# Expert weights picked beside the attention, and the last half batch summed in two banks

## The diff under test

In the first body, the second half's experts are picked at step 7 and weighted at step 8 instead of steps 9 and 12. TensorE turns the weights behind step 12 instead of step 13, and VectorE copies them out at its step 11 instead of 13. In the last half batch, each down matmul of 512 columns becomes two of 256, into two banks (DB and SC0); for the last chunk the first bank's columns are finished ahead of the second's. ScalarE then squares each bank's columns straight from PSUM, and TensorE sums the squares by a product with a column of ones. VectorE copies one bank out and adds the epsilon, ScalarE copies the other bank, and the turns run beside the power of GpSimd.

```diff
@@ gpsimd, end
-            ffn_pow(NB - 1, 1)
+            pool.wait_ge(last_means, 1)
+            power(frs[:, TPH:NT], ms_f[:, TPH:NT], TPH).then_inc(pow4, 1)
@@ tensor
             def down(f, k, first):
+                if f == NB - 1 and k >= NC:
+                    return down_by_columns(f, k)
...
+            def down_by_columns(f, k):
+                c, r, w, q = k % NC, rows(k % NC), chunk(k % NC), k % RING
+                final = c == NC - 1
+                if c == 0:
+                    pe.wait_ge(fo_ev, NH * f + 1)
+                    pe.wait_ge(out_ready, NH * f)
+                pe.wait_ge(hi_ready, f * STEPS + k + 1)
+
+                def terms(n, upper):
+                    cols = LAST_COLUMNS[n]
+                    if upper:
+                        nc.tensor.matmul(last_bank(n)[:, cols], Wd_h[0:r, w, :], H_h[0:r, q, cols], start=c == 0, stop=False)
+                        nc.tensor.matmul(last_bank(n)[:, cols], Wd_l[0:r, w, :], H_h[0:r, q, cols], start=False, stop=False)
+                    else:
+                        return nc.tensor.matmul(last_bank(n)[:, cols], Wd_h[0:r, w, :], H_l[0:r, q, cols], start=False, stop=final)
+
+                terms(0, True)
+                if not final:
+                    terms(1, True)
+                    pe.wait_ge(lo_ready, f * STEPS + k + 1)
+                    terms(0, False)
+                    terms(1, False).then_inc(d_ps, 1)
+                else:
+                    pe.wait_ge(last_lower, 1)
+                    terms(0, False).then_inc(last_columns, 1)
+                    terms(1, True)
+                    terms(1, False).then_inc(last_columns, 1)
@@ tensor, body
-                    if k == at + 7 and first:
+                    if k == at + 6 and first:
                         weightsT(f, 1)
@@ tensor, end
             for t in range(TPH):
-                pe.wait_ge(last_evacuated, t // 2 + 1)
+                pe.wait_ge(last_squared, t // 2 + 1)
+                last = nc.tensor.matmul(GB[2][:, t:t + 1], Y[:, t, :], ones[:, 0:1], start=True, stop=True)
+            last.then_inc(last_sums, 1)
+            for t in range(TPH):
+                pe.wait_ge(last_copied, 1) if t // 2 == 0 else pe.wait_ge(fo_ev, NH * NB)
                 last = nc.tensor.transpose(GB[t // 2][:, t * P:(t + 1) * P], OF[:, 1, t * P:(t + 1) * P], ident[:, :])
-                last.then_inc(fT_ps, 1) if t % 2 == 1 else None
+                last.then_inc(last_turned, 1) if t % 2 == 1 else None
@@ scalar, end
-            act.wait_ge(d_ps, NB * STEPS)
-            for q in range(2):
-                c = slice(2 * q * P, 2 * (q + 1) * P)
-                nc.scalar.activation(OF[:, 1, c], DB[:, c], ACT.Copy).then_inc(last_evacuated, 1)
-            for t in range(TPH):
-                act.wait_ge(fT_ps, NH * (NB - 1) + 2 + t // 2)
-                i, c = TPH + t, slice(t * P, (t + 1) * P)
-                last = squares_of(Y[:, i, :], GB[t // 2][:, c], ms_f[:, i:i + 1])
-            last.then_inc(f_squared, 1)
+            for n in range(2):
+                act.wait_ge(last_columns, n + 1)
+                nc.scalar.activation(Y[:, 2 * n:2 * n + 2, :].rearrange("p t d -> p (t d)"), last_bank(n)[:, LAST_COLUMNS[n]],
+                                     ACT.Square, scale=ROOT).then_inc(last_squared, 1)
+            nc.scalar.activation(OF[:, 1, LAST_COLUMNS[1]], last_bank(1)[:, LAST_COLUMNS[1]], ACT.Copy).then_inc(fo_ev, 1)
@@ vector, body
                     if k == at + 1:
                         epsilon(b)
+                        if first:
+                            pick_experts(NH, tiles(1))
                     if k == at + 2:
                         x1(b, 0)
+                        if first:
+                            expert_weights(NH, tiles(1))
                     if k == at + 4:
                         x1(b, 1)
-                    if k == at + 6 and first:
-                        expert_weights(NH, tiles(1))
+                    if k == at + 5 and first:
+                        weightsT(f, 1)
...
-                    if k == at + 7 and first:
-                        weightsT(f, 1)
...
-                    if k == at + 3 and first:
-                        pick_experts(NH, tiles(1))
@@ vector, end
+            dve.wait_ge(last_squared, 1)
+            v.tensor_copy(OF[:, 1, LAST_COLUMNS[0]], last_bank(0)[:, LAST_COLUMNS[0]]).then_inc(last_copied, 1)
+            dve.wait_ge(last_sums, 1)
+            v.tensor_scalar(ms_f[:, TPH:NT], GB[2][:, 0:TPH], EPS, None, ALU.add).then_inc(last_means, 1)
             dve.wait_ge(pow4, NH * NB)
             for t in range(TPH):
...
+                dve.wait_ge(last_turned, t // 2 + 1)
```

More of the change, by code:

```diff
@@ L227, in score_bank, with last_bank @@
             return (SC + [GB[((b - 1) * STEPS + SCORES_AT + 2) % 3]])[u % 3]
+        LAST_COLUMNS = [slice(0, 2 * P), slice(2 * P, HALF)]
+        def last_bank(n):
+            return [DB, SC[0]][n]
         x_first_half = sem("x_first_half")
@@ L326, in sandwich @@
         last_lower = sem("last_lower")
-        last_evacuated = sem("last_evacuated")
+        last_columns = sem("last_columns")
+        last_squared = sem("last_squared")
+        last_sums = sem("last_sums")
+        last_means = sem("last_means")
+        last_copied = sem("last_copied")
+        last_turned = sem("last_turned")
         last_out = sem("last_out")
```

## The program it belongs to

```python
x = x + _layernorm(attn(_layernorm(x)))
x = x + _layernorm(ffn(_layernorm(x)))
# ffn:
scores = softmax(xf @ gate_w.T)
topw, topi = jax.lax.top_k(scores, 2)
topw = topw / (topw.sum(-1, keepdims=True) + 1e-20)
wdense = zeros((T, 8)).at[arange(T)[:, None], topi].set(topw)
eo = einsum('eti,eih->eth', silu(xf @ wg) * (xf @ wu), wd)
y = einsum('te,eth->th', wdense, eo) + silu(xf @ swg) * (xf @ swu) @ swd
```

## Baseline

| what | value |
|---|---|
| median of three runs | 375.04 us |
| the profiled execution's own time | 376.95 us |
| its span | 375.2 us |
| TensorE matmul busy | 357.3 us (95%) |
| VectorE busy | 261.6 us (70%) |
| ScalarE busy | 255.2 us (68%) |
| GpSimd busy | 214.5 us (57%) |
| share of the ending chain on TensorE | 70% |
| mean granted TensorE clock | 0.987 |

### Profiler output for the unedited kernel

How to read it: one execution, slowest core, us unless ns; L and a number is a source line. 1 busy time by engine, 2 the same in 40 slices (tenths; PEclk the granted TensorE clock), 3 DMA queues, 4 the chain that set the end, 5 groups by cost and what they waited for, 6 DMA issues and landing times.

```text
span 375.2 us, 5931 instructions
## 1 busy us (share of the span) xinstructions
PE 357.3 (95%) x1838; PEld 290.3 (77%) x1838; DVE 261.6 (70%) x617; ACT 255.2 (68%) x651; POOL 214.5 (57%) x244
## 2 busy tenths in 40 slices
PE   8999889999799999999999999999999999999993
PEld 7779678788578788879778778879878877887882
DVE  4887778668875976666776885766647875584662
ACT  4674885766878766664998856765896765655652
POOL 4826967216676664404789665314577576666762
PEclk9998999999899999999999999999999999999998
DMA  6920043200074018501300008620310019651000
GB/s 194 288 61 3 1 129 119 63 3 1 0 194 117 9 44 245 157 30 33 108 30 29 2 30 232 148 72 30 97 43 2 28 40 240 177 184 40 26 2 28
DMA packets 27454, 30.74 MB, mean 82 GB/s; under 512 B 3128, under 2 KB 16160, under 8 KB 27424
## 3 DMA queue, kind: packets, MB, share of 16 engines
q1 hardware_dynamic: 26848, 30.24, 28.3%
q10 hardware_dynamic: 576, 0.13, 0.2%
HBM read 28.14 MB, written 2.23 MB: 81 GB/s over the span
## 4 chain that ended last, share of the span: by engine, by line
PE 70%; ACT 12%; DVE 8%; issue 4%; POOL 2%; DMA 2%; SPq 0%; POOLq 0%; DVEq 0%; ACTq 0%
PE SC L692 8%; PE DB L781 6%; PE DB L782 6%; PE DB L787 6%; PE GB L333 6%; PE GB L335 5%; PE UB L333 5%; PE GB L334 5%; PE UB L334 5%; PE UB L335 5%; ACT OT L964 4%; PE SC L590 2%; DMA bv_b<-in_L_attn_bv 2%; PE SC L658 2%; PE SC L623 1%
## 5 line engine op out<-in xcount | busy, mean ns | idle before, releaser
L509 POOL TENSOR_TENSOR H_l<-work,H_h 128x512 fp32r<-128x512 f32 (+1 forms) x111 | 143.1, 1292 | 115.5 <-ACT H_h L1073 93.1
L1073 ACT ACTIVATE H_h<-work 128x512 fp32r<-128x512 f32 (+1 forms) x112 | 70.2, 627 | 18.1 <-DVE work L1471 17.0
L1458 DVE TENSOR_TENSOR work<-UB,WS 128x512 f32<-128x512 f32 x88 | 60.4, 686 | 29.8 <-PE UB L335 29.4
L1079 ACT ACTIVATE GB<-GB 128x512 f32<-128x512 f32 x88 | 51.4, 587 | 29.2 <-PE GB L335 28.6
L1471 DVE TENSOR_TENSOR work<-work,GB 128x512 f32<-128x512 f32 x88 | 60.4, 686 | 7.1 <-issue 3.3
L333 PE MATMUL GB<-Y_h,Wg_h 128*128 128x512 f32 (+1 forms) x112 | 48.0, 428 | 0.4 <-DVE Y_l L1382 0.2
L333 PE MATMUL UB<-Y_h,Wu_h 128*128 128x512 f32 (+1 forms) x112 | 45.0, 402 | 0.9 <-DVE work L1473 0.9
L781 PE MATMUL DB<-H_h,Wd_h 128*128 128x512 f32 (+1 forms) x112 | 45.2, 404 | 0.3 <-ACT OF L1087 0.3
L335 PE MATMUL GB<-Y_h,Wg_l 128*128 128x512 f32 (+1 forms) x112 | 44.8, 400 | 0.0
L782 PE MATMUL DB<-H_h,Wd_l 128*128 128x512 f32 (+1 forms) x112 | 44.5, 398 | 0.0
L787 PE MATMUL DB<-H_l,Wd_h 128*128 128x512 f32 (+1 forms) x112 | 44.4, 396 | 0.0
(11 more groups left out here) (242 smaller groups left out, 682.2 us busy)
## 6 DMA issues: line engine op xcount, KB each, us to landing
WS<-wT_rows SPq DMA_DIRECT2D x32, 256.0 KB, 4.1
WS<-wT_rows SPq DMA_DIRECT2D x16, 224.0 KB, 4.2
WS<-wT_rows SPq DMA_DIRECT2D x16, 192.0 KB, 3.7
WS<-wT_rows SPq DMA_DIRECT2D x16, 160.0 KB, 4.0
WS<-wT_rows SPq DMA_DIRECT2D x16, 128.0 KB, 4.3
out<-X SPq DMA_DIRECT2D x7, 256.0 KB, 2.3
X<-in_L_attn_x SPq DMA_DIRECT2D x3, 512.0 KB, 5.1
WS<-wT_rows SPq DMA_DIRECT2D x16, 96.0 KB, 3.5
```

The lines of the kernel that those rows point to most:

```text
L509: nc.gpsimd.tensor_tensor(H_l[0:r, q, :], H[0:r, q, :], H_h[0:r, q, :].bitcast(F32), ALU.subtract).then_inc(lo_ready, 1)
L1073: nc.scalar.activation(H_h[0:r, k % RING, :], H[0:r, k % RING, :], ACT.Copy).then_inc(hi_ready, 1)
L1079: nc.scalar.activation(GB[s % 3][:, :], GB[s % 3][:, :], ACT.Silu).then_inc(s_ready, 1)
L1458: v.tensor_tensor(TU[:, s % 2, :], UB[s % 2][:, :], WS[:, w, :], ALU.mult).then_inc(u_used, 1)
```

## Measured

Faster: a run takes 0.95% less time than it did.

The changed kernel took 371.56 us (median of six runs, 370.66 to 372.71), against 375.0 us before (median of six, 374.9 to 376.79). The ratio is 0.9905, with a 95% interval of 0.9884 to 0.9925: faster by 0.95%. Executions of one kernel, before and after alike, fall into two groups some 1.7 us apart, of which both profiled executions belong to the longer one, and within a group the change is worth about 4.2 us (374.9 to 370.7, 376.6 to 372.5). Positions are therefore compared with step 13 of the same trace.

The account below looks back on a forecast made before the run. TensorE was taken to bound the kernel, one 512-column matmul every 0.23 us outside a few stalls. 375.04 - 3.7 (end of batch 1's attention) - 0.9 (tail) = 370.4 us, range 369.4 to 372.0.

Parts of the forecast that it names:

- the end of the first attention: End of batch 1's attention: stall and slow clock to go, 4.1 us together, about 0.4 given back, net -3.7 us.
- the tail: After the last matmul: power starts near 369.4 instead of 370.65 us, -1.2; half-width matmuls cost +0.3; net -0.9 us.
- The stall for the weights: End of batch 1's attention: TensorE's 2.16 us wait until VectorE has weighted the second half's experts was to go.
- The slow clock: Behind the stall: nine matmuls at granted clock 0.57 take 4.1 instead of 2.1 us; 2.0 us was to go.
- The give-back: First region: ScalarE stays as busy and step 16's up projection needs a product behind it; about 0.4 us lost again.
- The half-width matmuls: Last half batch, 14 down chunks of six matmuls: 0.12 us each, 0.72 us a chunk against 0.70, +0.3 us in all.
- The rival that the loads would bind: Half-width matmuls wait 0.19 us each for weight loads: 6.2 us more, near 376.6 us; chance of slower 0.02.
- The terms as given: Tail: squares of bank 1 start about 368.2 us, take 0.4, sums with added epsilon some 0.6; power near 369.4.

## Review

### Why the prediction was right, and where a step of it failed

The forecast was 370.4 us, from 3.7 us at the end of the first attention and 0.9 us in the tail. The kernel took 371.56 us, inside the range of 369.4 to 372.0. The gain was forecast as 4.6 us; it is 3.4 by the medians and 4.2 between the shorter executions of both kernels. Measured alone, the two parts are worth 3.5 and 1.0 us by the medians (371.49 and 374.07 us against 375.03). The size was nearly right; one of its reasons was wrong, and that the first part came so near is partly luck: the second 2 us of it were there for another reason than the one given.

**The main cause** is that VectorE's queue no longer holds TensorE twice. Before, VectorE weighted the experts at step 12, and TensorE stood 2.16 us for the weights. VectorE then took a variance and step 13's product ahead of copying the turned weights out of their bank, and the copy, at 102.36 us, released TensorE's next turn at 102.73 us. Lines of VectorE's timeline in the kernel before:

```profile
98.24 0.87 DVE L1280 BATCH_NORM_STATS2 st_x<-X 128x6 f32<-128x128 f32 x4
99.15 1.09 DVE L1291 TENSOR_TENSOR dif_x<-st_x 128x4 f32<-128x4 f32 x1
...
101.03 0.68 DVE L1458 TENSOR_TENSOR work<-UB,WS 128x512 f32<-128x512 f32 x1
101.75 0.69 DVE L1471 TENSOR_TENSOR work<-work,GB 128x512 f32<-128x512 f32 x1
102.36 0.27 DVE L1449 COPY wT<-SC 32x128 f32<-32x128 f32 x1
```

In the changed kernel the weights are ready by 89.1 us and the copy is taken at 94.34 us; the next turn starts at 98.34 us with no wait, and step 15 stands 4.39 us earlier. With the turn and copy alone put back to step 13 the changed kernel took 371.57 us, waited 1.70 us at the next turn, and step 15 stood only 2.49 us earlier: 2.5 us belong to the early weights and, on top of them, 1.9 us to the early copy, of which 0.9 reach the end of the run. The early copy without early weights won nothing: with the two variances moved behind the copy in the kernel before, the copy ran at 99.31 us, and the kernel took 375.21 us against 375.2. In that trace the slow matmuls held the next turn, which came 0.40 us earlier, and a longer wait for ScalarE four steps on took this back. The Trainium skill, in "PSUM — Partial Sum Buffer", section "Engine vs sequencer instructions", calls the queues of ScalarE and VectorE "strict FIFO". The trace of the kernel before agrees: the copy's input was there from 98.8 us, and it ran only behind the variance and the product.

**The stall for the weights (2.16 us, expected to go): right.** The first step behind it stands 2.36 us earlier.

**The slow clock (2.0 us, expected to be won as such, with "their inputs were there all along"): wrong.** This is the step that failed. The granted clock of 0.57 behind the stall was real, and cost nothing. With nine extra matmuls in the stall the clock was 1.00, TensorE waited 1.92 us at the next turn, and the ratio to before was 1.0004. With the old order in the first body and the new tail, the same stall of 2.15 us was followed by full clock and a wait of 1.82 us. The nine slow matmuls took nearly as long as VectorE needed to get to its copy, so the sum counted the right stretch under the wrong name. The inputs of the projections were there; the bank of the turn behind them was not free. What could have been seen beforehand is the 0.30 us of idle ahead of that turn: a small wait at the end of a slow stretch means that something else is nearly as late.

**The give-back (0.4 us lost again to VectorE and ScalarE): undersized.** It is 0.97 us: 0.69 us at step 16, where TensorE waits for VectorE's product of step 14, and the rest at the first down product of the second half, behind ScalarE's copy of DB. With the variance and the normalisation ahead of that product moved back, the first wait went and the second grew from 0.27 to 0.86 us, and 0.2 us of the 0.97 were won again. As 4.39 us were won first instead of 4.1, the net is 3.4 us at step 19 (3.7 expected).

**The half-width matmuls (0.3 us): slightly oversized.** They follow each other after 0.12 us, not after the 0.19 us of a weight load. A step of the last half batch takes 2.11 us against 2.10, which makes about 0.1 us over 14 chunks. The rival that the loads would bind, with 376.6 us, did not come about; as the 370.4 it is added to already held 0.3 for the same matmuls, its own sum is 376.3.

**The tail (GpSimd's power 1.2 us earlier): oversized, and offset by the point above.** Counted from the last gate matmul, the power starts 0.85 us earlier (7.56 us behind it before, 6.71 after). From the end of the second square to the end of the added epsilon it took 1.03 us instead of the 0.6 expected: the four one-column products appear as eight matmul records, 1.02 us from first to last. The terms as given (368.2, 0.4 and 0.6) come to 369.2 us and not 369.4, so 0.2 us of this was covered without a reason. The net of the tail, 0.9 us, was met because two errors of nearly one size cancelled: the cost of the half-width matmuls was put 0.2 us too high, and the gain of the power 0.3 us.

### What to carry to other kernels

A slow or idle stretch is worth only what the next wait leaves of it: look for what releases the instruction behind it, also when its wait is short, before the whole stretch goes into the sum. A copy that frees a bank belongs on its engine's queue as soon as its input is there, ahead of work that nobody waits for yet; early inputs without the early copy kept little more than half of the 4.39 us at the next turn, and three quarters of the 3.55 us at the end of the run. Where VectorE and ScalarE are as full as in these steps, part of what TensorE wins comes back as a wait for their next products, and the reorderings tried moved the wait more than they removed it.

### What the runs showed of the hardware that was not expected

The granted clock does not fall after every stall. From 98.5 to 102.5 us it was 0.57 both in the trace of before, after 2.16 us of standing, and in the one with the variances behind the copy, after 2.17 us; from 100 to 102 us it was 0.50 in both, the lower of its two levels (1.2 of 2.4 GHz). After 2.15 us of standing with the new tail alone it stayed at 1.00, from 96.5 to 101 us. In the two traces where it fell it had also fallen between 24 and 32 us, and in the third it had not; the cause is not settled.

Small VectorE operations next to GpSimd's split took five times their usual time. Timeline of the kernel before:

```profile
96.12 1.27 POOL L509 TENSOR_TENSOR H_l<-work,H_h 128x512 fp32r<-128x512 f32 x1 [0.55 <-issue]
...
96.23 1.20 DVE L1438 TENSOR_TENSOR wsel<-picks,eg 128x32 f32<-128x32 f32 x1
```

The same form takes 0.24 us at its fastest; here it ended as the GpSimd operation did. It stands in the chain that ends the stall for the weights, so about 1.0 us of these 2.16 us (an estimate, 1.20 less 0.24) is this one operation's lengthening. In the variance ahead of the copy the first difference took 1.09 us (99.15 us in the kernel before) where it takes 0.17 in the kernel after at 100.72 us. Whether moving these alone would have shortened the stall was not tried. The moved picks met the same at another place (1.21 us at 82.25 us, against 0.19 us at its fastest), where VectorE had time to spare. The Trainium skill, in "SBUF — State Buffer", section "SBUF: two separate sides", says that a VectorE operation with two SBUF inputs and a GpSimd operation hold the shared ports in turn, whole instructions at a time; both rows agree with it.
